# A two-block attention and feed-forward kernel: the third group of rotated keys moves from GpSimd to VectorE, and rows are normalised with tensor-scalar operations

**Profiler page.** One profiled execution on the slowest core, in us unless ns is written; L12 is line 12 of the kernel. 1 busy time (PEld: TensorE's weight loads), 2 busy tenths in 40 slices (PEclk: granted clock), 3 DMA queues, 4 the chain that ended last, 5 costly groups with the idle time before them and its releaser, 6 DMA issues.

```text
span 798.5 us, 24209 instructions
## 1 busy us (share of the span) xinstructions
PE 715.7 (90%) x9208; PEld 583.9 (73%) x9208; DVE 571.6 (72%) x1597; ACT 414.7 (52%) x879; POOL 428.1 (54%) x494
## 2 busy tenths in 40 slices
PE   2598999999999999999999989999999999867565
PEld 2377878888887888888788868888888888644343
DVE  4566656876786687678668746667676766679996
ACT  2244345444454544445454434656566666448887
POOL 2664535755574575557457544555555555335540
PEclk9799789999999999999999999999999999979989
DMA  9300000000000000000000000000000000000001
GB/s 263 83 10 10 2 10 10 2 8 8 8 0 8 8 0 8 8 8 0 8 0 0 4 8 6 10 11 5 8 4 8 4 8 0 2 1 14 27 26 41
DMA packets 23388, 12.91 MB, mean 16 GB/s; under 512 B 6272, under 2 KB 22480, under 8 KB 23344
## 3 DMA queue, kind: packets, MB, share of 16 engines
q1 hardware_dynamic: 22528, 11.96, 5.5%
q10 hardware_dynamic: 816, 0.36, 0.2%
HBM read 10.21 MB, written 2.10 MB: 15 GB/s over the span
## 4 chain that ended last, share of the span: by engine, by line
PE 36%; POOL 25%; issue 23%; DVE 11%; ACT 2%; POOLq 1%; DVEq 0%; ACTq 0%
POOL a_turned L549 8%; POOL a_qr L550 7%; POOL a_k_turned L558 6%; PE bank L1537 5%; PE bank L1570 4%; POOL a_kr L559 3%; PE bank L1555 2%; PE bank L1513 2%; PE bank L935 2%; DVE f_h_max L1764 1%; PE bank L955 1%; PE bank L1601 1%; PE bank L975 1%; PE bank L1494 1%; PE bank L867 1%
## 5 line engine op out<-in xcount | busy, mean ns | idle before, releaser
L549 POOL TENSOR_TENSOR a_turned<-a_turned,a_rope 128x512 f32<-128x512 f32 x64 | 81.9, 1280 | 175.4 <-DVE a_turned L631 175.4
L786 ACT ACTIVATE a_probs<-bank 77x512 f32<-77x512 f32 x128 | 71.0, 592 | 66.9 <-PE bank L939 66.2
L767 ACT COPY a_vs<-bank 77x512 f32<-77x512 f32 x64 | 37.3, 583 | 105.2 <-PE bank L869 105.2
L628 DVE TENSOR_TENSOR a_straight<-bank,a_rope 128x512 f32<-128x512 f32 x64 | 44.0, 688 | 62.6 <-PE bank L869 58.5
L550 POOL TENSOR_TENSOR a_qr<-a_straight,a_turned 128x512 f32<-128x512 f32 x64 | 82.4, 1287 | 5.0
L656 DVE TENSOR_REDUCE a_am<-bank 128x6 bf16<-128x462 f32 (+1 forms) x96 | 50.3, 580 | 34.4 <-PE bank L913 34.4
L935 PE MATMUL bank<-a_qr,a_kr 64*77 64x128 f32 x1024 | 71.3, 279 | 2.2 <-ACT a_probs L786 0.6
L955 PE MATMUL bank<-a_vs,a_probs 77*64 77x65 f32 x2048 | 69.0, 226 | 3.5 <-DVE f_lora_aT L159 2.0
L955 PEld LDWEIGHTS bank<-a_vs,a_probs 77*64 77x64 f32 x2048 | 64.5, 141 | 7.5 <-issue 3.9
L935 PEld LDWEIGHTS bank<-a_qr,a_kr 64*77 64x77 f32 x1024 | 56.5, 145 | 16.7 <-ACT a_fold L781 8.5
L975 PE MATMUL bank<-a_wo,a_oTn 128*128 128x128 f32 x512 | 64.0, 278 | 0.0
(11 more groups left out here) (254 smaller groups left out, 1922.1 us busy)
## 6 DMA issues: line engine op xcount, KB each, us to landing
out<-x_all SPq DMA_DIRECT2D x8, 256.0 KB, 2.3
x_all<-in_x_dram SPq DMA_DIRECT2D x7, 256.0 KB, 5.3
a_ctx_in<-in_ctx SPq DMA_DIRECT2D x16, 77.0 KB
a_mask_in<-in_mask SPq DMA_DIRECT2D x16, 77.0 KB
a_wv<-in_ctx SPq DMA_DIRECT2D x16, 77.0 KB
a_wq<-in_Wq SPq DMA_DIRECT2D x1, 512.0 KB, 4.7
a_wk<-in_Wk SPq DMA_DIRECT2D x1, 512.0 KB, 6.4
a_wv<-in_Wv SPq DMA_DIRECT2D x1, 512.0 KB, 7.6
```

Source lines behind the costliest of these rows:

```text
L549: steps.link(nc.gpsimd.tensor_tensor(tv, tv, rope[:, 1:2, :].broadcast_to([128, 4, S]), ALU.mult))
L628: steps.did(nc.vector.tensor_tensor(straight[k % 3][:].rearrange("p (n s) -> p n s", s=S), pv.rearrange("p (n s) -> p n s", s=S), rope[:, ...
L786: nc.scalar.activation(probs[:, 4 * g:4 * g + 4, :], ps[ST_BANK[g]][0:KL, :].rearrange("p (h s) -> p h s", s=S), ACT.Exp).then_inc(s_free[ ...
```

**Starting point.**

| | before |
|---|---|
| time, median of 3 runs | 795.41 us (794.9 to 795.66) |
| profiled execution: time / span | 800.38 us / 798.5 us |
| granted TensorE clock, mean | 0.965 |
| TensorE busy (share of the span) | 715.7 us (90%) |
| VectorE busy | 571.6 us (72%) |
| GpSimd busy | 428.1 us (54%) |
| ScalarE busy | 414.7 us (52%) |
| chain that ended last | PE 36%, POOL 25%, issue 23%, DVE 11% |

**Reference program.**

```python
def rope(x):                      # positions along s, pairs of neighbours along d
    x1, x2 = x[..., 0::2], x[..., 1::2]
    out_even, out_odd = x1 * cos - x2 * sin, x1 * sin + x2 * cos
    return jnp.stack([out_even, out_odd], axis=-1).reshape(x.shape)

def L0_xattn(q, k, v, Wq, Wk, Wv, Wo, mask):      # 16 heads of 64
    Q, K, V = heads(q @ Wq), heads(k @ Wk), heads(v @ Wv)
    Q, K = rope(Q), rope(K)
    attn = softmax(where(mask == 0, -INF, einsum('bqhd,bkhd->bhqk', Q / 8, K)))
    return einsum('bhqk,bkhd->bqhd', attn, V).reshape(...) @ Wo

x = x + L0_xattn(layernorm(x), ctx, ctx, ...)     # 16 heads of 64, rotated
x = x + L0_ffn(layernorm(x), ...)                 # one 128 x 128 product, int4 weight, LoRA
x = x + L1_xattn(layernorm(x), ctx, ctx, ...)     # 16 heads of 8, no rotation
x = x + L1_ffn(layernorm(x), ...)                 # gated, 512 wide, quantised
```

**Modification.** The third group of keys no longer goes to GpSimd. A new function of VectorE, `rope_last_keys`, multiplies the bank by the signed sines into `k_turned[0]`, multiplies the bank by the cosines in place, shuffles `k_turned[0]` into `k_straight[0]` and subtracts that from the bank into `kr` (the sign of the sines is the reverse after the swap, so the sum becomes a difference). It waits for the addition of group 0 on GpSimd, whose buffers it takes. ScalarE's cast of the third group waits for the release of the bank. The rows' scale and the normalised rows, so far made by scalar_tensor_tensor with two SBUF tensors, are made by tensor_scalar with one SBUF tensor and per-row scalars, the scale in two operations in place of one; the variance plus epsilon is a tensor_scalar in all stages (the memset of EPS stays).

```diff
--- before.py
+++ after.py
@@ -216,7 +216,7 @@
         for j in range(2):
             steps.did(vector.bn_aggr(self.mv[:, j, :], self.st6[:, j, :]))
         steps.wait()
-        vector.tensor_tensor(self.var[:], self.mv[:, :, 1], self.var[:], ALU.add).then_inc(self.stats_ready, 1)
+        vector.tensor_scalar(self.var[:], self.mv[:, :, 1], EPS, None, ALU.add).then_inc(self.stats_ready, 1)
 
     def deviation(self, pool, p):
         pool.wait_ge(self.stats_ready, p + 1)
@@ -564,7 +564,7 @@
             rope_turn(0, 0, k)
             if k == 1:
                 pre(1)
-        for k in range(3):
+        for k in range(2):
             rope_keys(0, 0, k)
 
         def slot(b, p, P, j, more):
@@ -577,10 +577,10 @@
                 if pair(p, PAIRS - 2):
                     t["start"].deviation(pool, 0)
             elif more:
-                for k in range(3):
+                for k in range(2):
                     rope_keys(p + 1, 1 - P, k)
 
-        pairs_loop(pool, slot, steps, 14)
+        pairs_loop(pool, slot, steps, 12)
 
     def vector(dve, second):
         steps = Steps(dve, dve_step)
@@ -599,15 +599,18 @@
             for j in range(2):
                 steps.did(nc.vector.bn_aggr(mv[:, j, :], st6[:, j, :]))
             steps.wait()
-            nc.vector.tensor_tensor(var[:], mv[:, :, 1], var[:], ALU.add).then_inc(stats_ready, 1)
+            nc.vector.tensor_scalar(var[:], mv[:, :, 1], EPS, None, ALU.add).then_inc(stats_ready, 1)
 
         def normalised_rows(p):
             steps.wait()
             dve.wait_ge(rstd_ready, p + 1)
-            steps.link(nc.vector.scalar_tensor_tensor(scale[:], kept[:], -1.0, rstd[:], ALU.is_ge, ALU.mult))
             for j in range(2):
-                last = nc.vector.scalar_tensor_tensor(xhat[:, j, :], x[:, 2 * p + j, :], mv[:, j, 0:1],
-                                                      scale[:, j:j + 1].broadcast_to([S, D]), ALU.subtract, ALU.mult)
+                steps.did(nc.vector.tensor_scalar(scale[:, j:j + 1], kept[:, j:j + 1], -1.0, rstd[:, j:j + 1],
+                                                  ALU.is_ge, ALU.mult))
+            steps.wait()
+            for j in range(2):
+                last = nc.vector.tensor_scalar(xhat[:, j, :], x[:, 2 * p + j, :], mv[:, j, 0:1], scale[:, j:j + 1],
+                                               ALU.subtract, ALU.mult)
                 if j == 0:
                     steps.did(last)
             last.then_inc(xhat_ready, 1)
@@ -636,13 +639,31 @@
             bk, n = T[0], 2 * (hi - lo)
             dve.wait_ge(a_full[bk], a_count(p, T) + 1)
 
-            dve.wait_ge(k_roped, 3 * p + max(k - 1, 0))
+            dve.wait_ge(k_roped, 2 * p)
             pv = pa[bk][:, 0:n * KL]
             sv = k_straight[k % 2][:, 0:n * KL].rearrange("p (n s) -> p n s", s=KL)
             steps.did(nc.vector.tensor_tensor(sv, pv.rearrange("p (n s) -> p n s", s=KL),
                                               rope[:, 2:3, 0:KL].broadcast_to([128, n, KL]), ALU.mult))
             nc.vector.stream_shuffle(k_turned[k % 2][:, 0:n * KL], pv,
                                      mask=[lane ^ 1 for lane in range(32)]).then_inc(a_free[bk], 1)
+
+        def rope_last_keys(p, P):
+            T, (lo, hi) = K_TASK[2], K_GROUPS[2]
+            bk, n = T[0], 2 * (hi - lo)
+            dve.wait_ge(a_full[bk], a_count(p, T) + 1)
+
+            dve.wait_ge(k_roped, 2 * p + 1)
+            pv = pa[bk][:, 0:n * KL]
+            view = lambda a: a[:, 0:n * KL].rearrange("p (n s) -> p n s", s=KL)
+            steps.link(nc.vector.tensor_tensor(view(k_turned[0]), view(pa[bk]),
+                                               rope[:, 3:4, 0:KL].broadcast_to([128, n, KL]), ALU.mult))
+            steps.did(nc.vector.tensor_tensor(view(pa[bk]), view(pa[bk]),
+                                              rope[:, 2:3, 0:KL].broadcast_to([128, n, KL]), ALU.mult))
+
+            steps.link(nc.vector.stream_shuffle(k_straight[0][:, 0:n * KL], k_turned[0][:, 0:n * KL],
+                                                mask=[lane ^ 1 for lane in range(32)]))
+            nc.vector.tensor_tensor(kr[P][:, lo:hi, :, :].rearrange("p t j s -> p (t j s)"), pv,
+                                    k_straight[0][:, 0:n * KL], ALU.subtract).then_inc(a_free[bk], 1)
 
         def maxima(b, P, j):
             for m in range(3):
@@ -691,10 +712,10 @@
         for k in range(2, Q_GROUPS):
             rope_queries(0, 0, k)
         masks(1, 1)
-        for k in range(3):
-            rope_keys(0, 0, k)
-            if k == 0:
-                normalised_rows(1)
+        rope_keys(0, 0, 0)
+        normalised_rows(1)
+        rope_keys(0, 0, 1)
+        rope_last_keys(0, 0)
         maxima(0, 0, 0)
         split_turned(1, 1)
 
@@ -739,7 +760,7 @@
                 if last_pair(p):
                     next(second)
                 if more:
-                    rope_keys(p + 1, 1 - P, 2)
+                    rope_last_keys(p + 1, 1 - P)
                 residual(b - 1)
                 if pair(p, 1):
                     t["ffn_weights"].add_lora(dve, po[1])
@@ -750,7 +771,7 @@
                     maxima(b + 1, 1 - P, 0)
                 if more_pre(p):
                     split_turned(p + 2, P)
-        pairs_loop(dve, slot, steps, 40)
+        pairs_loop(dve, slot, steps, 46)
         next(second)
         residual(B - 1)
 
@@ -772,7 +793,10 @@
             nc.scalar.copy(qb[P][:, 2 * k:2 * k + 2], qr[P][:, 2 * k:2 * k + 2])
 
         def cast_keys(p, P, k):
-            act.wait_ge(k_roped, 3 * p + k + 1)
+            if k < 2:
+                act.wait_ge(k_roped, 2 * p + k + 1)
+            else:
+                act.wait_ge(a_free[K_TASK[k][0]], a_count(p, K_TASK[k]) + 1)
             lo, hi = K_GROUPS[k]
             nc.scalar.copy(kb[P][:, lo:hi], kr[P][:, lo:hi]).then_inc(cast_done, 1)
 
```

**Effect.** The kernel now needs 1.6% less time.

| | before | after |
|---|---|---|
| time, median | 795.15 us (794.75 to 795.66, 4 runs) | 782.64 us (781.74 to 784.2, 4 runs) |
| ratio | | 0.9839, 95% interval 0.9817 to 0.986 |
| profiled execution: time / span | 800.38 / 798.5 us | 781.74 / 779.9 us |
| granted TensorE clock, mean | 0.965 | 0.971 |
| TensorE / VectorE / GpSimd busy | 715.7 / 571.6 / 428.1 us | 711.0 / 571.1 / 402.7 us |

The change is 12.5 us faster, 1.6%. The two profiled spans differ by more, 18.6 us, since the profiled execution of before had a lower granted clock early on: 0.88 from 50 to 100 us and 0.96 from 100 to 150 us, against 0.95 and 1.00 after.

A forecast was written before the change was run, and what follows sets the result against it. TensorE, working almost without a break, was taken to bound the steady pairs. Savings of 9.4 us steady, 0.7 for a pair ahead and 1.5 prologue made 11.6; less 1.6, 795.4 less 10 gave 785.4 us, range 782.5 to 790.5.

The forecast's parts named there:

- the steady term: First attention, steady pairs: TensorE's wait for the third group's cast goes whole, 0.72 us a pair, 9.4 us in 13 waits.
- what was taken off the sum: Whole kernel: 1.6 us of the 11.6 us sum left to new small waits and clock.
- The third cast, 1.1 us earlier: Steady pair, ScalarE: the third group's cast ends about 240.4, 1.1 us earlier and 0.4 us before TensorE needs it.
- Why the rows are shorter: Steady pair, VectorE: two row operations of 1.2 us each, stretched while GpSimd ran, should fall to about 0.35 each.
- The other way to the end: Steady pairs: rows and scales still held, third cast at 241.6 or later, normalisation 1 us late; about 799 us, slower 0.05.
- The prologue: Prologue, TensorE: about 1.5 us of the 2.9 us wait there goes.

**Why the prediction was right in its mechanism and too small in its sum.**

**What the measured 12.5 us is.** The main cause is one wait of TensorE in each pair of the first attention, for ScalarE's cast of the third group of keys, which came last because GpSimd rotated all three groups one behind the other. With the third group on VectorE its cast ends at 229.94 us in a pair in which TensorE starts the product that needs it at 230.40, without a wait, and the period of a pair falls from 27.90 to 27.07 us. The kernel before has fourteen such waits behind the prologue; at 0.83 us each they are 11.6 us. The first of these products, in the prologue, starts 1.4 us earlier (34.25 to 32.88 us). That makes 13.0 us, an estimate from these rows, against 12.5 measured. With nothing changed in the kernel before but one GpSimd operation of the third group left out, the kernel took 783.29 us and the period was 27.07 us as well. That shows the cause without the new code. The load of GpSimd isn't it: two operations of about 0.7 us each, added on GpSimd to the changed kernel where nobody waits for them, left the time at 782.72 us.

**The step that failed: the size of the steady term, and what was taken off the sum.** The prediction named this wait, the chain behind it and that it would go whole. It priced it at 0.72 us from the wait's row, 9.4 us in 13 pairs, and then held back 1.6 us of an 11.6 us sum for new small waits and clock, with no row for either. A pair gained 0.83 us, not 0.72. A wait's row counts from the modelled end of the matmul ahead, and that matmul's 0.40 us contain 0.17 us which a following matmul overlaps; start to start the break was 0.85 us longer, not 0.68. The mean of 0.72 us also hides that twelve of the thirteen waits were 0.64 to 0.68 us and the last one 1.46. That last one did not give more than the others: its pair got 0.81 us shorter, as a new wait of 0.58 us for the residual (the addition of the output into x) stands there in the changed kernel. This is the only new wait for the residual, and no repeated one appeared; the clock from 150 to 420 us was 1.00 in both kernels. So the 1.6 us held back were for nothing. The section "Step-by-step: what each phase is for" in the Trainium skill's page "TensorE: Matmul & The Clock Gate" says that the drain of one matmul overlaps the fill of the next and that an isolated one cannot hide it; the traces here agree, with 0.17 us. The time of 782.64 us lies at the very edge of the range of 782.5 to 790.5 us, and the ratio 0.9839 times 795.15 us, 782.35, just beyond it.

**The third cast, 1.1 us earlier: about right, by two errors that cancel.** Measured from the start of the rows' scale, the cast ended 1.2 us earlier than before. The prediction put the rows' end at 1.1 us after the scale's start, at about 0.35 us for each row operation, as elsewhere in the kernel. In fact one takes 0.35 us and the other 1.2 us (346 ns minimum, 1216 ns maximum), 1.47 us together in place of 2.42. It also had the third group wait for the buffers of group 0 for 0.6 us, and that time went into the longer rows instead: the four key operations began right behind the rows and took 1.93 us together, as forecast with about 0.48 us each. The cast then ended about 0.45 us ahead of TensorE; 0.4 was forecast. That the two errors cancel is luck.

**Why the rows are shorter: not as the prediction said.** It laid the gain to the row operations themselves. With the row operations back in their old form and only the scale in its new one the kernel still took 783.08 us, and the two row operations still 0.35 and up to 1.28 us. So their form is not what counts, and the traces point at the moment at which they begin. GpSimd's operation ahead of the addition of group 0 in the kernel before is

```profile
234.63 1.11 POOL L558 TENSOR_TENSOR a_k_turned<-a_k_turned,a_rope 128x462 f32<-128x462 f32 x1
```

and it ends at 235.74. The old scale, one 128x2 operation, started at 235.32 and took 0.45 us, until just behind that end. The first row operation started at 235.80, 0.02 us ahead of the start of GpSimd's next operation by the records, and was held for all of it; the second was held for the one behind. The new scale, two 128x1 operations, isn't held: it takes 0.31 us while GpSimd is busy. So in the kernel after the first row operation is already waiting when GpSimd's operation ends at 225.39, and it gets through in 0.35 us from its start, although GpSimd's next one starts 0.08 us later; the second waits for that one. In the prologue, with GpSimd idle, two row operations take 0.61 us in the old form and 0.60 in the new. The Trainium skill's page "SBUF — State Buffer", section "Who interferes with whom", states that a VectorE operation with two SBUF inputs contends with a GpSimd operation that reads SBUF, that tensor_scalar can also enter a mode that takes the shared port pair, and that whoever issues first holds it for the whole instruction while the other blocks. The traces agree that both forms are held: the rows are, and the 128x2 variance takes 0.69 us in either form, where it takes 0.16 to 0.17 with GpSimd idle. Which of two operations 0.02 us apart was issued first, their records do not settle, so this account of the order is argued from the starts and not shown by a run of its own.

**The other way to the end: the right risk, by another route.** The prediction's adverse case was that the rows stay held, the third cast comes too late and the normalisation with it, at about 799 us. The keys moved alone, with slow rows, took 797.7 us (ratio 1.0027, 1.0001 to 1.0054). That the two times are close is luck, as the cast was in time there. The wait of 0.70 us in each pair was for the residual, which stands behind the third group in VectorE's program and whose bank TensorE needs for the last third of the attention values; the prediction followed neither. With the residual put ahead of the third group and the rows still slow the kernel took 786.04 us, and most of the last 3 us or so were the cast again, 0.19 us late in each pair. The row operations alone, with the keys left on GpSimd, took 794.68 us (ratio 0.9979, 0.9956 to 1.0002). So neither half of the change is worth more than 0.4% alone; together they are worth 1.6%.

**The variances in the middle stage.** They do nothing there. The operation takes 0.17 us against 0.16 before, and the stretch between the first and the last of GpSimd's `a_rstd` operations there is 191.1 us against 191.0.

**The prologue: right in place and size.** The prediction took 1.5 us there from the wait for the cast of the keys. The rows of the waits seem to say otherwise: that wait went only from 2.9 to 2.7 us, and one further ahead, for the bank that VectorE's rotation frees, from 4.0 to 2.9. But the waits stand one behind the other, and what counts is the start of the product that needs the cast. Here it is before, after, with the row operations alone changed, and with the keys alone moved:

```profile
34.25 1.21 PE L904 MATMUL bank<-a_am,identb 128*128 128x308 bf16 x3 [2.89 <-ACT a_kb L777]
...
32.88 1.21 PE L928 MATMUL bank<-a_am,identb 128*128 128x308 bf16 x3 [2.68 <-ACT a_kb L801]
...
34.31 1.21 PE L907 MATMUL bank<-a_am,identb 128*128 128x308 bf16 x3 [4.46 <-ACT a_kb L780]
...
32.73 1.21 PE L925 MATMUL bank<-a_am,identb 128*128 128x308 bf16 x3 [1.71 <-ACT a_kb L798]
```

Counted from VectorE's first multiply of the keys in each trace (23.73, 23.74, 23.99 and 23.37 us), that is 10.52, 9.14, 10.32 and 9.36 us. So 1.4 us were won. Shorter rows without the moved keys gave 0.2 of it, as TensorE then waits 4.46 us for the cast instead; the moved keys with slow rows gave 1.2.

**What to carry to other kernels.**

Price a wait of TensorE by the distance between the starts of the matmuls on both sides, against the same distance where no wait lies; the idle time in the row leaves out the overlap (0.68 against 0.85 us here). Where several waits follow one another, compare the start of what comes behind the last of them and not the waits one by one. When work moves to another engine, follow every release that stands behind it in that engine's program order, not only the result that the move was made for: here, with slow rows, a residual addition that came 1.1 us later in its pair than before gave back all of the gain. Where VectorE operations meet a busy GpSimd, look at which small operation decides whether the next one is already waiting when a GpSimd operation ends.

**What the runs showed of the hardware.**

- A multiply of 128x308 from a PSUM bank with an SBUF operand back into the same bank takes 0.486 us (486 to 488 ns in 12 of 12), against 0.479 into SBUF (478 to 480 ns). The last subtraction of bank and SBUF takes 478 to 480 ns in 12 of 12. GpSimd was at work beside all of these; with the keys alone moved the subtraction ran after GpSimd had stopped, and took the same 479 ns.
- VectorE's 128x1 tensor_scalar operations with per-row scalars in SBUF are not held by GpSimd (188 to 206 ns in 24 of 24; two together take 0.31 us beside GpSimd and 0.33 with GpSimd idle). The 128x2 variance is held, in the tensor_scalar form (686 to 702 ns) as in the tensor_tensor form (681 to 695 ns).
- There is a gap of 0.08 us between two of GpSimd's operations. A VectorE row operation that was waiting when it opened got through in about 0.35 us from its start and the next one took 1.2 us; one that started 0.02 us ahead of GpSimd's next operation was held for all of it.
